# Layer 0 of a graph network as one stage: ten dense chunks, their edge counts built as 16-bit pairs beside their strip units

## The edit

Layer 0 becomes one stage of the form of the later layers: chunks 0 to 9 dense, 10 to 24 gathered, 117 groups instead of 149. The first chunk's sets are built in steps 0 to 5, the others spread up to the last seven steps; strip units are spread from step 9 on. Within a step TensorE and ScalarE do all sets first, then the units. Two sub-tiles are now added into one PSUM bank, the second's one-hots times 256, and ScalarE evicts 392 16-bit values instead of 784 bytes. One-hot buffers go from three to two, count banks are three single ones. In layer 0 widened counts have one buffer of two units instead of two. The counts lie in DRAM by piece, stored in 104 transfers of 64 columns (448 bytes in a row) instead of 52 of 128, and a piece is read as one run of 3,584 bytes per partition. The per-chunk keys are loaded from DRAM, some weights wait in another place, and the scratch for dynamic DMA is halved.

```diff
-DENSE_CHUNKS = 13
-EARLY = 12
-FIRST_PAIRS = 6
-HOTS = 3
+FIRST_DENSE = 10
+AHEAD, FRONT, LIGHT = 6, 12, 7
+FIRST_BUILT, FIRST_STRIP = 6, 9
+COUNT_BANKS = 3
+HOTS = 2
...
+def in_turn(a, b):
+    return [(False, x) for x in b] + [(True, x) for x in a]
...
+    def sets_to(self, step):
+        if step < FIRST_BUILT:
+            return -(-CHUNK_SETS * (step + 1) // FIRST_BUILT)
+        return min(SETS, CHUNK_SETS - (CHUNK_SETS - SETS) * (step + 1 - FIRST_BUILT) // (self.end - FIRST_BUILT))
+    def units_to(self, step):
+        all_units = self.dense * STRIP_UNITS
+        return max(0, min(all_units, -(-all_units * (step + 1 - FIRST_STRIP) // (self.end - FIRST_STRIP))))
...
+            def store_eighth(e):
+                sp.wait_ge(counts_out, (e + 1) * EIGHTH_PAIRS)
+                c, q = divmod(e, EIGHTHS)
+                sp.dma_start(adjacency[c, :, :, q * ROW:(q + 1) * ROW], eighth_rows[:, e % 2, :, :]).then_inc(counts_stored[e % 2], 16)
...
-                rows = adjacency.rearrange("(i q) p e -> i p q e", q=4)[k.strip_chunk(i), :, :, at:at + PIECE * QUARTER]
-                sp.dma_start(raw[:, p % 2, :, :], rows).then_inc(raw_loaded[p % 2], 16)
+                sp.dma_start(raw[:, p % 2, :, :].rearrange("p q e -> p (q e)"), adjacency[i, :, k.piece(i, p), :]).then_inc(raw_loaded[p % 2], 16)
...
             def count_edges(q):
-                of = four_banks[:, q % 2 * 2:q % 2 * 2 + 2, 0:KEYS]
-                nc.scalar.activation(to.rearrange("p k (b d) -> p b k d", d=SUB), of.rearrange("p b (k d) -> p b k d", d=SUB),
-                                     ACT.Copy).then_inc(counts_out, 1)
+                eighth, j = divmod(q, EIGHTH_PAIRS)
+                if j == 0:
+                    wait(act, counts_stored[eighth % 2], 16 * (eighth // 2))
+                act.wait_ge(built, q + 1)
+                nc.scalar.activation(eighth_counts[:, eighth % 2, :, j * SUB:(j + 1) * SUB],
+                                     count_banks[q % COUNT_BANKS][:, 0:KEYS].rearrange("p (k d) -> p k d", d=SUB), ACT.Copy).then_inc(counts_out, 1)
...
+            def expand_unit(k, i, p, u):
+                act.wait_ge(raw_loaded[p % 2], k.pieces_loaded(i, p))
+                if k.first:
+                    wait(act, unit_used, unit - (len(UNITS) - 1))
+                else:
+                    wait(act, unit_used, unit - (RING_UNITS - 1))
...
+                for step in range(k.steps):
+                    gru_steps(step, 2, 3)
+                    work = in_turn(range(k.units_to(step - 1), k.units_to(step)), range(k.sets_to(step - 1), k.sets_to(step)))
+                    for at, (is_unit, n) in enumerate(work):
+                        if at == min(3, len(work) - 1):
+                            gru_steps(step, 4)
+                        if is_unit:
+                            unit_after(n)
+                        else:
+                            for q in range(n * SET_PAIRS, (n + 1) * SET_PAIRS):
+                                count_edges(q)
...
             def one_hots(m):
                 wait(dve, built, (m - HOTS + 1) * SET_PAIRS)
...
+                    key = of[:, at + t:at + t + 1]
+                    if t % 2 == 0:
+                        ops.tensor_scalar(key_hot[m % HOTS][:, t, :], key_cols, key, None, ALU.is_equal)
+                    else:
+                        ops.tensor_scalar(key_hot[m % HOTS][:, t, :], key_cols, key, 256.0, ALU.is_equal, ALU.mult)
...
+                    at = cuts(e - a, 4)
+                    for m in range(a + at[0], a + at[1]):
+                        one_hots(m)
+                    select_next(k, c, s, TAIL_GROUPS)
+                    for m in range(a + at[1], a + at[2]):
+                        one_hots(m)
...
+                    if step < k.steps - 1:
+                        combine(k, c, s)
+                        for m in range(a + at[2], a + at[3]):
+                            one_hots(m)
+                        gru_steps(step)
+                        for m in range(a + at[3], e):
+                            one_hots(m)
...
                 for t in range(SET):
+                    q = m * SET_PAIRS + t // 2
                     if t % 2 == 0:
-                        wait(pe, counts_out, m * SET_PAIRS + t // 2 - 1)
-                    last = mm(four_banks[:, t, 0:KEYS], low_hot[m % HOTS][:, t, :], key_hot[m % HOTS][:, t, :], start=True, stop=True)
+                        wait(pe, counts_out, q - (COUNT_BANKS - 1))
+                    last = mm(count_banks[q % COUNT_BANKS][:, 0:KEYS], low_hot[m % HOTS][:, t, :], key_hot[m % HOTS][:, t, :],
+                              start=(t % 2 == 0), stop=(t % 2 == 1))
...
+                for step in range(k.steps):
+                    c, s = c0 + step // STEPS, step % STEPS
+                    sum_group(k, c, s)
...
+                    gru_steps(step, 2, 4)
+                    for is_unit, n in in_turn(range(k.units_to(step - 1), k.units_to(step)), range(k.sets_to(step - 1), k.sets_to(step))):
+                        if is_unit:
+                            i, m = divmod(n, STRIP_UNITS)
+                            sum_unit(k, i, *divmod(m, len(UNITS)))
+                        else:
+                            build_counts(n)
...
+                    gru_steps(step, 1)
+                    if step < k.steps - 1:
+                        place_group(k, c, s)
...
-    nc = bacc.Bacc("TRN2", target_bir_lowering=False, num_devices=1, dynamic_dma_scratch_size=8192)
+    nc = bacc.Bacc("TRN2", target_bir_lowering=False, num_devices=1, dynamic_dma_scratch_size=4096)
```

More of the change, by code:

```diff
@@ L159, with __init__ @@
 class Stage:
[L166 to L173, removed]
+    def __init__(self, layer):
+        self.layer = layer
+        self.first = layer == 0
+        self.dense = FIRST_DENSE if self.first else DENSE_CHUNKS
+        self.c0 = self.dense
+        self.gathered_chunks = LAST - self.dense
+        self.steps = GROUPS - self.dense * STEPS
+        self.n_pieces = self.dense * PIECES
+        self.end = self.steps - LIGHT
+        first, end = (self.c0 - 1, STEPS - 1), (LAST, TAIL_GROUPS - 1)
         self.groups = [divmod(g, STEPS) for g in range(first[0] * STEPS + first[1], end[0] * STEPS + end[1] + 1)]
@@ L176, in __init__ @@
         self.staged = end[0] + 1 - first[0]
[L177 to L182, removed]
+        self.moves = LAST - self.c0
+        self.old_loads = (CHUNKS, 0) if self.first else (self.dense + 1, self.gathered_chunks)
+        earlier = [Stage(n) for n in range(layer)]
+        self.v = layer * CHUNKS
         self.group = sum(len(e.groups) for e in earlier) - (first[0] * STEPS + first[1])
@@ L195, in pieces_to @@
-    def pieces_to(self, step):
[L197 to L200, removed]
+        self.spread_gru()
+    def sets_to(self, step):
+        if step < FIRST_BUILT:
+            return -(-CHUNK_SETS * (step + 1) // FIRST_BUILT)
+        return min(SETS, CHUNK_SETS - (CHUNK_SETS - SETS) * (step + 1 - FIRST_BUILT) // (self.end - FIRST_BUILT))
@@ new lines, in units_to, with widened_to @@
+    def units_to(self, step):
+        all_units = self.dense * STRIP_UNITS
+        return max(0, min(all_units, -(-all_units * (step + 1 - FIRST_STRIP) // (self.end - FIRST_STRIP))))
+    def widened_to(self, step):
+        if step < FIRST_STRIP - 1:
+            return 0
+        return min(self.dense * STRIP_UNITS, self.units_to(step) + len(UNITS))
+    def pieces_to(self, step):
+        if step >= self.end:
+            return self.n_pieces + (0 if self.layer == LAYERS - 1 else min(AHEAD, step + 1 - self.end))
+        if self.first:
+            return self.units_to(step) // len(UNITS)
+        return FRONT - (FRONT - self.n_pieces) * (step + 1) // self.end
@@ L202, in pieces_at @@
     def pieces_at(self, step):
-        before = AHEAD[min(1, self.layer - 1)] if step < 0 else self.pieces_to(step - 1)
+        before = AHEAD if step < 0 else self.pieces_to(step - 1)
         return [divmod(m, PIECES) for m in range(before, self.pieces_to(step))]
     def strip_end(self, i):
-        return next(t for t in range(-1, LAYER_STEPS) if self.pieces_to(t) >= (i + 1) * PIECES)
+        return next(t for t in range(-1, self.steps) if self.pieces_to(t) >= (i + 1) * PIECES)
     def spread_gru(self):
-        ready = [(self.strip_end(i) + 2, i) for i in range(DENSE_CHUNKS)]
@@ L215, in spread_gru @@
-        ready += [((d + 1) * STEPS + (2 if d < PAIRS - 1 else 1), DENSE_CHUNKS + d) for d in range(PAIRS)]
+        ready = [(self.strip_end(i) + 2, i) for i in range(self.dense)]
+        ready += [((d + 1) * STEPS + (2 if d < self.gathered_chunks - 1 else 1), self.dense + d) for d in range(self.gathered_chunks)]
         self.gru_at, at = {}, -3
-        for step, chunk in sorted(ready) + [(LAYER_STEPS, LAST)]:
+        for step, chunk in sorted(ready) + [(self.steps, LAST)]:
             at = self.gru_at[chunk] = max(step, at + 3)
@@ L219, in spread_gru @@
```

(176 more changed lines are left out.)

495 lines of the change are left out of this document (165 added, 330 removed).

## The computation

```python
h = relu(layernorm(x))
h = relu(h @ enc_w1.T + enc_b1) @ enc_w2.T + enc_b2
for w in conv_w:                                   # five layers
    m = h @ w
    agg = segment_sum(m[src], dst, n_nodes)        # 200,000 rows of 128 floats
    gi, gh = agg @ wih.T + bih, h @ whh.T + bhh
    r, z = sigmoid(gi_r + gh_r), sigmoid(gi_z + gh_z)
    h = (1 - z) * tanh(gi_n + r * gh_n) + z * h
out = x + sigmoid(relu(relu(h) @ dec_w1.T + dec_b1) @ dec_w2.T + dec_b2)
```

## Baseline

| | before |
|---|---|
| time, median of 3 (lowest, highest) | 5584.5 us (5582.8, 5586.8) |
| time of the profiled execution | 5559.6 us |
| its span in the profile | 5557.9 us |
| busy: TensorE / VectorE / ScalarE / GpSimd | 4749.7 / 2356.8 / 3700.7 / 4017.4 us |
| chain that ended last, by engine | GpSimd 60%, issue 20%, TensorE 12%, DMA 4% |
| granted clock, mean | 0.946 |

### One profiled run, no edit

The page is one execution under the profiler, slowest core; times in us unless marked ns, Lnnn a source line. Parts: engine busy times, 40 slices in busy tenths (PEclk is TensorE's granted clock), DMA queues, the critical chain, the costliest instruction groups (busy, mean ns, idle before and its releaser), DMA issues.

```text
span 5557.9 us, 63872 instructions
## 1 busy us (share of the span) xinstructions
PE 4749.7 (85%) x21358; PEld 3498.6 (63%) x21358; DVE 2356.8 (42%) x6086; ACT 3700.7 (67%) x3175; POOL 4017.4 (72%) x4195
## 2 busy tenths in 40 slices
PE   5566666668887999999899999989999988999997
PEld 3333333336665777777677777767777767777775
DVE  7687878852332333333333333323333332333333
ACT  3566666656665777776577677667777756777774
POOL 2577777767775777777677777767777776777776
PEclk9888888889998999999999999999999999999998
DMA  5755655566768777778777777977777787777775
GB/s 189 236 197 192 209 200 191 199 213 201 211 207 271 226 229 223 227 230 275 216 221 225 221 221 226 284 221 217 224 227 220 221 275 225 218 213 215 216 216 151
DMA packets 830906, 1222.34 MB, mean 220 GB/s; under 512 B 88449, under 2 KB 656130, under 8 KB 823954
## 3 DMA queue, kind: packets, MB, share of 16 engines
q1 hardware_dynamic: 629888, 669.78, 39.7%
q0 software_dynamic: 200288, 546.90, 32.0%
q10 hardware_dynamic: 434, 1.81, 0.1%
HBM read 1031.88 MB, written 186.25 MB: 219 GB/s over the span
## 4 chain that ended last, share of the span: by engine, by line
POOL 60%; issue 20%; PE 12%; DMA 4%; DVE 2%; ACT 1%; POOLq 1%; SPq 0%; DVEq 0%; ACTq 0%
POOL messages L826 60%; PE four_ps L1791 5%; DMA messages<-table,src_stage 3%; PE agg_ps L1681 2%; PE four_ps L1626 1%; DMA raw<-adjacency 1%; ACT room L988 1%; DVE gate_r L1186 0%; PE agg_ps L1688 0%; PE r_ps L1697 0%; PE four_ps L1752 0%; PE z_ps L1697 0%; PE r_ps L1701 0%; PE r_ps L1634 0%; PE four_ps L1702 0%
## 5 line engine op out<-in xcount | busy, mean ns | idle before, releaser
L826 POOL DMA_INDIRECT messages<-table,src_stage x4151 | 3983.4, 960 | 1456.5 <-issue 1250.5
L1013 ACT ACTIVATE counts<-raw 128x2048 fp32r<-128x2048 uint8 x1624 | 2634.8, 1687 | 512.6 <-PE four_ps L1791 304.3
L1791 PE MATMUL four_ps<-counts,parts 128*128 128x512 f32 x11368 | 2795.7, 403 | 78.2 <-ACT counts L1013 61.0
L1791 PEld LDWEIGHTS four_ps<-counts,parts 128*128 128x128 f32 x11368 | 2150.9, 191 | 629.4 <-issue 170.1
L1285 DVE TENSOR_TENSOR selection<-agg_ps,dst_stage 128x1024 fp32r<-128x1024 bf16 x522 | 635.4, 1217 | 2409.3 <-PE agg_ps L1688 2408.5
L1681 PE MATMUL agg_ps<-messages,selection 128*128 128x256 f32 x4151 | 696.4, 314 | 413.4 <-DMA messages<-table,src_stage 412.7
L1681 PEld LDWEIGHTS agg_ps<-messages,selection 128*128 128x128 f32 x4151 | 592.1, 206 | 474.3 <-DMA messages<-table,src_stage 473.3
L988 ACT ACTIVATE room<-four_ps 128x784 uint8<-128x784 f32 x832 | 631.3, 821 | 340.6 <-PE four_ps L1752 338.8
L1752 PE MATMUL four_ps<-room 128*128 128x392 bf16 x1664 | 441.9, 369 | 203.7 <-ACT room L988 126.5
L1419 DVE TENSOR_SCALAR room<-room 128x392 bf16<-128x392 f16 x1664 | 443.4, 329 | 144.7 <-PE four_ps L1752 139.7
L1752 PEld LDWEIGHTS four_ps<-room 128*128 128x128 bf16 x1664 | 117.4, 103 | 497.5 <-DVE room L1422 169.0
(11 more groups left out here) (175 smaller groups left out, 2468.9 us busy)
## 6 DMA issues: line engine op xcount, KB each, us to landing
raw<-adjacency SPq DMA_DIRECT2D x812, 448.0 KB
adjacency<-room SPq DMA_DIRECT2D x52, 1568.0 KB, 6.1
messages<-table,src_stage POOLq DMA_INDIRECT x4151
parts<-table SPq DMA_DIRECT2D x35, 1792.0 KB, 13.1
table<-table_stage SPq DMA_DIRECT2D x108, 512.0 KB, 5.8
h_old<-states SPq DMA_DIRECT2D x120, 256.0 KB, 5.1
states<-h_new SPq DMA_DIRECT2D x108, 256.0 KB, 4.7
table<-room SPq DMA_DIRECT2D x12, 512.0 KB, 3.0
```

The costliest lines, as they stand in the source:

```text
L826: nc.gpsimd.indirect_dma_start(messages[:, slot, t, :, :].rearrange("p i f -> p (i f)").bitcast(F32), None, table[k.layer % 2], bass.Indir ...
L1013: nc.scalar.activation(to, of, ACT.Copy).then_inc(expanded, 1)
L1791: last = mm(strip_ps, parts[:, block, half, :], counts[:, p % 2, at, :], start=(p == 0 and at == 0 and half == 0), stop=(p == PIECES - 1 a ...
```

## On the chip

Change in run time: +1.0%.

The changed kernel takes 5643.4 us (median of 6, 5637.7 to 5649.4) against 5584.6 us; the ratio is 1.0105, with a 95% interval of 1.0092 to 1.0118. It is slower by 1.05%.

What follows compares the result with a forecast made beforehand. Layer 0, until then paced by GpSimd's gathers, was put at TensorE's work plus waits: 100 steps of 12.5 us (1250), 16 light ones (163), changeover 25, together 1440 instead of 1575 us; kernel 5450 us, range 5310 to 5590.

Steps and rivals of the forecast that it cites:

- Fewer gathers: Layer 0: 931 gathers instead of 1,189; at the old pace, with a 25 us changeover, it would end 370 us sooner.
- TensorE's work per step: Layer 0, about 100 steps: sets 3.9 us, strip units 5.0, everything else about 2.8, together 11.7 us, already above the gathers.
- The waits on top of it: Layer 0: TensorE waits for one-hots and widened units, put at 0.8 us a step, making the step 12.5 us.
- The way to the other side: Layer 0: one-hots wholly in TensorE's chain, 14.5 us a step, layer 1640 us, kernel about 5650; chance of slower 0.18.
- Layers 1 to 4: The layers after layer 0: claimed to stay paced by gathers, with no saving counted there.

## Review

### Why the prediction was wrong

The forecast was 5450 us, 2.4% faster, in a range of 5310 to 5590; 5643 us, 1.05% slower, was measured.

**The main cause.** With all sets of a step ahead of its strip units, TensorE stood still for 3.3 us of every 14.5 us step of layer 0, 2.6 us of it on two handovers: the evictions of counts, which waited mostly for count stores that SyncE issues behind piece loads, and VectorE's one-hots. With sets and units merely alternating, and nothing else changed, the kernel took 5301.9 us, 341 us less than the changed kernel and 5.0% less than the kernel before. With sets still first, but the stores issued ahead of the piece loads and four of the five VectorE operations of a set (the key one-hots) left out, it took 5287.7 us, the same ratio to the kernel before (0.950). So the one-stage layout brought more than was forecast, and the order of the work inside a step cost more than all of it.

That the one-hots come late because they have two buffers instead of three is argued and not shown: no run put the third back. The kernel before, with three buffers and 4.2 sets a step, had 0.45 us a step of such waits (37.8 us in the 83 steps of 345 to 1205 us), the changed kernel 1.35.

**Fewer gathers: right as far as the runs go.** The forecast was that 117 groups instead of 149, paced by gathers, would take about 370 us out of layer 0 if nothing else held it up. With the alternating order layer 0 took 1309 instead of 1575 us, 266 us less, at 10.9 us a step, where the kernel before took 10.3 (665 gathers in 860 us, in which GpSimd waited 201 us for its own issuing and 2 us for TensorE; the forecast had 10.2).

**TensorE's work per step: right in the sum, partly by luck.** It was put at 11.7 us. In 345 to 1345 us of the changed kernel TensorE was busy 773.65 us in 69 steps, 11.2 us each. Counted in the same way, the strip units took 5.8 us instead of 5.0 (401.0 / 69), the sets 3.5 instead of 3.9 (243.1 / 69), and all the rest 1.9 instead of 2.8: errors that cancel.

**The waits on top of it: the step that failed.** TensorE's waits were put at 0.8 us a step, for a step of 12.5 us. Measured were 3.3 us idle (226 us in 69 steps), for a step of 14.5 us:

| TensorE waits for | us per step |
|---|---|
| one-hots from VectorE | 1.35 |
| evictions of counts | 1.2 |
| widened counts and the strip's result | 0.65 |

The rest, 0.1 us, are small waits. Of the wait for evictions 0.3 us a step was left with the stores issued in time (24.6 us in 79 steps), so about 0.9 us comes from the stores.

The prediction named the first and the third and gave both together too little; the store it put at nothing, without a reason. Two microseconds a step more, 14.5 against 12.5, are 200 us over some 100 steps, about the whole distance between 5450 and 5643.

**The count store was missed, though its order was in the code.** SyncE too runs its part of a step in program order. A step's store stood behind piece loads that wait for ScalarE to widen the units, and with all sets first the widening comes after the evictions: in the step looked at, the last eviction for a store ended at 1228.1 us and the store went out at 1239.4, right behind a load released at 1239.05. It landed 7 us later, inside the next step's burst, where evictions needed its buffer. Moving the stores ahead of the loads, with the sets still first, took the kernel from 5643 to 5491.5 us and ScalarE's wait for stores in 1000 us of the layer from 145 us to none that the list shows.

**The way to the other side met the time but only part of the cause.** It put the one-hots of each four-set step wholly into TensorE's chain, 14.5 us a step, about 5650 us. Step and time came out so, which is in part luck: TensorE waited only 1.35 us a step for one-hots, and leaving the key one-hots out saved only 93 us by itself (5550.7 us), since TensorE then waited for the stores (119.5 us in 1000, against 83.9). The two losses hide each other. By the ratios to the kernel before, which ran beside each, issuing the stores in time was worth 142 us alone, leaving the key one-hots out 85 us alone, both together 339 us. The run without key one-hots gives VectorE less work than the kernel needs, so its share is an upper bound.

**The clock went with it.** Over 1000 us of layer 0 the mean granted clock was 0.90 in the changed kernel, where TensorE was busy 774 us, and 0.98 with alternating order, where it was busy 920 us; a strip matmul took 0.299 us of busy time in the first (401.0 / 1343) and 0.277 in the second (491.9 / 1778). So a part of TensorE's 11.2 us a step goes with the lower clock; with alternating order it was 10.0. Of the 3.6 us that alternating took off a step, 1.2 us are busy time and 2.4 us idle time. With the stores in time and nothing else, TensorE was busy 829 us and the clock 0.95, between the two; that the waits lowered the clock fits this, but no run shows it by itself. The prediction took its rates from stretches at 0.86 and 0.94.

**Layers 1 to 4 are unchanged, as forecast.** From layer 1's first gather to the end it is 3813.1 us against 3812.5, in one profile of each kernel. Reading a piece as one run and halving the scratch for dynamic DMA moved nothing there that shows.

### What to carry to other kernels

When two kinds of work share an in-order step, add up each engine's busy time and then follow every buffer round its whole loop, the transfer queue's program order included: a store that waits behind a load that waits for an engine is late by that engine's work. Try letting the two kinds alternate before buying more buffers: here, with the same two one-hot buffers and the same order of stores behind loads, that alone took 341 us off. What a third buffer would have given was not run. A fix for one order can be a loss in the other: the stores ahead of the loads saved 152 us with sets first and cost 52 us with sets and units alternating.

### What the runs showed of the hardware

Runs of 448 bytes in the count stores (184,000 more packets under 512 bytes) did not set the time by themselves: with the stores issued early ScalarE waited for none of them in 345 to 1345 us, and with the alternating order the transfer engines reached a share of 0.85 and GpSimd waited only 66 us of 1000 for TensorE to free its slots. But half the bytes took no less time to land. The two stores, first before, then after, with the size of one and the median us from issue to landing:

```profile
adjacency<-room SPq DMA_DIRECT2D x52, 1568.0 KB, 6.1
```
```profile
adjacency<-room SPq DMA_DIRECT2D x104, 784.0 KB, 6.8
```

The old stores wrote runs of 12,544 bytes (98 blocks of 128 columns). The new ones also run beside piece loads, which the old ones did not. The Trainium skill's page "DMA: Bandwidth & Descriptors" (Specifications) has transfers under 512 bytes below full rate; no run here varied the run length alone, so this is neither borne out nor denied.

ScalarE's eviction of 392 values took 0.497 us, against 0.82 us for 784 before. The Trainium skill's page "PSUM — Partial Sum Buffer" (Engine vs sequencer instructions) calls ScalarE's queue strict FIFO; the trace agrees: behind one eviction that waited 5.26 us for a store, until 1246.55 us, stood the copy of a table tile whose matmuls had ended at 1239.25, and it ran only at 1247.32.
